# Mixture-of-experts stage: rows that carry their destination, results stored to the tokens' rows, one unrolled pipeline of all tiles

**Profiler page.** The page is one execution under the profiler, slowest core; times in us unless marked ns, Lnnn a source line. Parts: engine busy times, 40 slices in busy tenths (PEclk is TensorE's granted clock), DMA queues, the critical chain, the costliest instruction groups (busy, mean ns, idle before and its releaser), DMA issues. The chain is left out here.

```text
span 2759.7 us, 52928 instructions
## 1 busy us (share of the span) xinstructions
PE 2267.0 (82%) x14901; PEld 1102.2 (40%) x14901; DVE 1936.5 (70%) x3301; ACT 1723.6 (62%) x3924; POOL 1377.8 (50%) x1533
## 2 busy tenths in 40 slices
PE   2799999999989859898417999999999997789990
PEld 0222222222222349898402222222222223679890
DVE  7778778778778755556647878778788875655553
ACT  1477777777777616565204878778778874356560
POOL 3477777777776567725732212112212103577175
PEclk9699999999999969999755999999999998799995
DMA  5744354344434033323223543443543522233233
GB/s 147 216 114 99 81 132 105 86 101 123 98 81 99 21 121 108 105 86 88 80 68 78 138 99 95 129 100 86 132 105 83 140 56 94 72 100 115 66 110 104
DMA packets 325556, 280.05 MB, mean 101 GB/s; under 512 B 47312, under 2 KB 305704, under 8 KB 325416
## 3 DMA queue, kind: packets, MB, share of 16 engines
q1 hardware_dynamic: 302984, 240.74, 33.6%
q0 software_dynamic: 16384, 33.59, 4.1%
q10 hardware_dynamic: 6064, 4.33, 0.5%
HBM read 153.20 MB, written 123.42 MB: 100 GB/s over the span
## 5 line engine op out<-in xcount | busy, mean ns | idle before, releaser
L937 DVE TENSOR_REDUCE aa_row_max<-aa_a_ps 128x2 f32<-128x1024 f32 x512 | 602.1, 1220 | 182.6 <-PE aa_a_ps L602 174.8
L937 DVE TENSOR_REDUCE ab_row_max<-ab_a_ps 128x2 f32<-128x1024 f32 x512 | 602.0, 1220 | 177.1 <-PE ab_a_ps L602 173.3
L729 ACT ACTIVATE wide_space<-aa_b_ps 128x512 f32<-128x512 f32 x1024 | 575.4, 599 | 213.4 <-PE aa_b_ps L620 208.0
L729 ACT ACTIVATE wide_space<-ab_b_ps 128x512 f32<-128x512 f32 x1024 | 575.4, 599 | 184.0 <-PE ab_b_ps L620 163.9
L1716 ACT ACTIVATE f_hiddenT<-f_up_ps,wide_space 128x128 f32<-128x128 f32 x1192 | 341.1, 369 | 228.8 <-PE f_down_ps L1680 196.2
L828 POOL TENSOR_TENSOR wide_space<-wide_space,aa_band 128x576 f32<-128x576 f32 x256 | 360.8, 1409 | 189.7 <-ACT wide_space L729 189.5
L620 PE MATMUL ab_b_ps<-ab_q_stack,ab_k_stack 99*128 99x512 bf16 x1024 | 370.9, 396 | 63.9 <-ACT wide_space L729 41.9
L620 PE MATMUL aa_b_ps<-aa_q_stack,aa_k_stack 99*128 99x512 bf16 x1024 | 369.3, 395 | 55.1 <-ACT wide_space L729 30.4
L1670 PE MATMUL f_up_ps<-f_xsT,wide_space 128*128 128x128 f32 x2384 | 330.7, 283 | 32.6 <-DVE wide_space L1754 29.0
L1436 POOL DMA_INDIRECT sorted_dram<-rows_space,rt_slot_of x256 | 273.8, 1069 | 141.4 <-issue 76.3
L1670 PEld LDWEIGHTS f_up_ps<-f_xsT,wide_space 128*128 128x128 f32 x2384 | 298.3, 197 | 47.0 <-DVE wide_space L1754 31.3
(11 more groups left out here) (260 smaller groups left out, 2703.4 us busy)
## 6 DMA issues: line engine op xcount, KB each, us to landing
f_xs<-sorted_dram SPq DMA_DIRECT2D x298, 64.0 KB
results_dram<-f_ys SPq DMA_DIRECT2D x298, 64.0 KB
aa_q_parts_dram<-rows_space SPq DMA_DIRECT2D x48, 384.0 KB, 6.9
aa_k_stack<-aa_k_parts_dram SPq DMA_DIRECT2D x96, 192.0 KB
aa_q_stack<-aa_q_parts_dram SPq DMA_DIRECT2D x96, 192.0 KB
ab_q_parts_dram<-rows_space SPq DMA_DIRECT2D x48, 384.0 KB
ab_k_stack<-ab_k_parts_dram SPq DMA_DIRECT2D x96, 192.0 KB
ab_q_stack<-ab_q_parts_dram SPq DMA_DIRECT2D x96, 192.0 KB
```

What stands on the lines that cost most here:

```text
L729: nc.scalar.activation(probs[:, slot % (2 * GROUP), c, :], b_ps[:, c % 2, :], ACT.Exp).then_inc(exp_done, 1)
L937: nc.vector.reduce_max(by_head[:, GROUP * g + 2 * i:GROUP * g + 2 * i + 2, c], a_ps[:, 2 * i:2 * i + 2, :], AX.X).then_inc(max_taken, 1)
```

**Starting point.**

- time, median of 3 runs: 2760.07 us (2759.38 to 2760.45)
- the profiled execution: its own time, its span: 2761.39 us, 2759.7 us
- TensorE / VectorE / ScalarE / GpSimd busy in the span: 82% / 70% / 62% / 50%
- mean granted TensorE clock: 0.917 of full speed
- hardware DMA queue q1: bytes, share of 16 engines' span: 240.74 MB, 33.6%
- layer 1: last result of a tile written at: 1342.71 us + 0.29
- layer 1: statistics complete at: 1404.55 us + 1.32

**Reference program.**

```python
x = x + attn_a(layernorm(x))          # with a relative position bias
x = x + ffn(layernorm(x))
x = x + attn_b(layernorm(x))
x = x + ffn(layernorm(x))             # the same weights again

def ffn(x_flat):                      # 8192 tokens x 128
    probs = softmax(x_flat @ gate_w.T)                # 8 experts
    topk_probs, topk_idx = top_k(probs, 2)
    hidden = relu(x_flat @ w1[e] + b1[e])             # 128 -> 512
    all_out = hidden @ w2[e] + b2[e]                  # 512 -> 128
    return sum(all_out[topk_idx] * topk_probs)
```

**Patch.** A row of the sorted tensor has 130 words: 128 values and a word on either side. A scatter writes the values with one of the two words, which says where the token's result belongs (first or second choice); the other stays zero. The sorted tensors are three now, one a chunk, and are filled with zeros at the start of each layer's attention, where before two were filled once. After each tile VectorE takes the larger of the two words and of the number of a spare row as 128 destinations, and GpSimd stores the tile by indirect DMA to these rows. Results wait in a ring of 52 tiles. What was gathered is then read by plain DMA in 8 pieces of 8 token tiles, pieces 0 and 1 in steps 74 and 76, the others after the last step. All 149 tiles are one unrolled sequence; the routing of chunk 2 is done in steps 8 to 38 of it. Left out below are new constants (the numbers of rows), names of semaphores, most of the old lines (the listing above has them), and the same indices written without loop registers in TensorE's and ScalarE's steps.

```diff
-AHEAD = 5
-COMBINE_PARTS = 12
+AHEAD = 6
+XS_RING = 8
+YS_RING = 52
+ROW_WORDS = EMBD + 2
+RETURNS = 13
+PIECE = 8
-assert all(n % ZERO_ROWS for n in SLOT_TILES)
+ZERO_ROWS = 3
+ZERO_STORES = sum(1 + (n % ZERO_ROWS > 0) for n in SLOT_TILES)
 
...
+                    if s == -1:
+                        router.clear_sorted(sp, zeros)
...
+
+    def clear_sorted(self, sp, zeros):
+
+        sp.wait_ge(self.zeros_set, 1)
+        zeros = zeros.rearrange("p (o e) -> p o e", o=1)
+        for dram in self.xs_dram:
+            rows = dram.rearrange("(p s) e -> p (s e)", p=P)
+            size = ZERO_ROWS * ROW_WORDS
+            whole = rows.shape[1] // size * size
+            runs = rows[:, 0:whole].rearrange("p (n e) -> p n e", e=size)
+            sp.dma_start(runs, zeros.broadcast_to(list(runs.shape))).then_inc(self.zeros_stored, 16)
+            if whole < rows.shape[1]:
+                sp.dma_start(rows[:, whole:], zeros[:, 0, 0:rows.shape[1] - whole]).then_inc(self.zeros_stored, 16)
+
+    def mark_rows(self, dve, lo, hi):
+
+        places = self.tables.places[:, SLOT_START[-1]:].rearrange("p (t i) -> p t i", i=2)
+        self.nc.vector.tensor_copy(self.rows[:, lo:hi, 1 + EMBD:], places[:, lo:hi, 0:1])
+        self.nc.vector.tensor_copy(self.rows[:, lo:hi, 0:1], places[:, lo:hi, 1:2])
...
+            for i in range(2):
+                last = nc.vector.tensor_scalar(self.slot_of[:, i, span], self.slot_f[:, i, span], float(ROW_WORDS),
+                                               float(1 - i), ALU.mult, ALU.add)
+            last.then_inc(self.routed, 1)
             dve.wait_ge(self.routed, c + 1)
...
     def scatter(self, pool, c, first, end):
 
         for n in range(first, end):
             t, i = CHUNK_START[c] + n // 2, n % 2
+            part = slice(1, ROW_WORDS) if i == 0 else slice(0, ROW_WORDS - 1)
             self.nc.gpsimd.indirect_dma_start(
-                out=self.xs_dram[c % 2], in_=self.x_norm[:, t, :], in_offset=None,
-                out_offset=bass.IndirectOffsetOnAxis(ap=self.slot_of[:, i, t:t + 1], axis=0)
-            ).then_inc(self.scattered[c], 16)
+                out=self.xs_dram[c].rearrange("s (e o) -> (s e) o", o=1), in_=self.rows[:, t, part], in_offset=None,
+                out_offset=bass.IndirectOffsetOnAxis(ap=self.slot_of[:, i, t:t + 1], axis=0)).then_inc(self.scattered[c], 16)
...
-        xs_dram, ys_dram = rows_dram
+
+        total = SLOT_START[-1]
+
+        def chunk_of(n):
+
+            return sum(n >= start for start in SLOT_START[1:-1])
+
+        GROUPS_OF = [(n + RETURNS - 1) // RETURNS for n in SLOT_TILES]
+
+        def group_of(n):
+
+            c = chunk_of(n)
+            return sum(GROUPS_OF[:c]) + (n - SLOT_START[c]) // RETURNS
+
+        group_sizes = [0] * sum(GROUPS_OF)
+        for n in range(total):
+            group_sizes[group_of(n)] += 1
...
+        ROUTE_STEPS = {8: 0, 11: 1, 14: 2, 19: 3, 26: 4, 34: 5, 38: 6}
+        FIND_STEP, EXP_STEP, COUNT_STEP = 43, 9, 23
+        FETCH_STEPS = {74: 0, 76: 1}
+        COMBINE_STEP = 80
+        PIECES = ALL_TILES // PIECE
...
+        def tile_steps(step):
+
+            for s in range(-2, total + 1):
+                step(s, lambda ahead: 0 <= s + ahead < total)
...
+                def load(n):
+                    c, buffer = chunk_of(n), n % XS_RING
+                    tiles = router.xs_dram[c].rearrange("(s p) e -> s p e", p=P)
+                    if n == SLOT_START[c]:
+                        sp.wait_ge(scattered[c], 16 * 2 * CHUNK_TILES[c])
+                    wait(sp, ys_ready, n - XS_RING + 1)
+                    sp.dma_start(xs[:, buffer, :], tiles[n - SLOT_START[c]]).then_inc(xs_loaded[buffer], 16)
+
+                def fetch(j):
+
+                    c = piece_chunk(j)
+                    for g, size in enumerate(group_sizes):
+                        if sum(GROUPS_OF[:c]) <= g < sum(GROUPS_OF[:c + 1]):
+                            sp.wait_ge(returned[g], 16 * size)
+                    for before in range(CHUNKS):
+                        sp.wait_ge(scattered[before], 16 * 2 * CHUNK_TILES[before])
+                    wait(sp, combined, j - 3)
+                    for i in range(2):
+                        first = total + i * ALL_TILES + j * PIECE
+                        rows = results_dram[first * P:(first + PIECE) * P, :]
+                        sp.dma_start(returned_rows[:, j % 4, :, i * EMBD:(i + 1) * EMBD],
+                                     rows.rearrange("(t p) e -> p t e", p=P)).then_inc(pieces_loaded[j % 4], 16)
+
+                def step(s, on):
+                    if on(AHEAD) and s + AHEAD >= AHEAD - 2:
+                        load(s + AHEAD)
+                    if s in FETCH_STEPS:
+                        fetch(FETCH_STEPS[s])
+
+                for n in range(AHEAD - 2):
+                    load(n)
+                tile_steps(step)
+                for j in range(len(FETCH_STEPS), PIECES):
+                    fetch(j)
+                for g, size in enumerate(group_sizes):
+                    sp.wait_ge(returned[g], 16 * size)
-                    for c in range(CHUNKS):
-                        sp.wait_ge(combined, c + 1)
-                        span = slice(CHUNK_START[c], CHUNK_START[c + 1])
-                        sp.dma_start(out_tiles[:, span, :], x_sb[:, span, :]).then_inc(out_stored, 16)
-                    sp.wait_ge(out_stored, 16 * CHUNKS)
+                    for j in range(PIECES):
+                        sp.wait_ge(combined, j + 1)
+                        rows = slice(j * PIECE, (j + 1) * PIECE)
+                        sp.dma_start(out_tiles[:, rows, :], x_sb[:, rows, :]).then_inc(out_stored, 16)
+                    sp.wait_ge(out_stored, 16 * PIECES)
...
-                scatter(0, router.scatters)
-                scatter(1)
-                for c in range(CHUNKS):
-                    gather(c)
-                    if c + 2 < CHUNKS:
-                        scatter(c + 2)
+                def scatter(c, first, end):
+                    if first == 0 or c == 0:
+                        pool.wait_ge(router.x_normed, CHUNK_START[c + 1] // TILES)
+                        pool.wait_ge(router.routed, c + 1)
+                    router.scatter(pool, c, first, end)
+
+                def give_back(n):
+
+                    pool.wait_ge(ys_ready, n + 1)
+                    nc.gpsimd.indirect_dma_start(
+                        out=results_dram, in_=ys[:, n % YS_RING, :], in_offset=None,
+                        out_offset=bass.IndirectOffsetOnAxis(ap=return_to[:, n:n + 1], axis=0)
+                    ).then_inc(returned[group_of(n)], 16)
+
+                scatter(0, router.scatters, 2 * CHUNK_TILES[0])
+                scatter(1, 0, 2 * CHUNK_TILES[1])
+                for n in range(SLOT_START[1]):
+                    give_back(n)
+                done = SLOT_START[1]
+                for n in range(0, 2 * CHUNK_TILES[2], 2):
+                    scatter(2, n, n + 2)
+                    give_back(done)
+                    done += 1
+                for n in range(done, total):
+                    give_back(n)
...
-                        parity, buffer = number(c, -1)(s0) % 2, number(c, -1)(s0) % RING
-                        wait(dve, ys_stored[buffer], st.at(lambda s: 16 * ring_before(c, -1, buffer)(s)))
-                        dve.wait_ge(down_full, st.at(lambda s: number(c, -1)(s) + 1))
-                        nc.vector.tensor_tensor(ys[:, buffer, :], down_ps[:, parity, 0:EMBD],
-                                                w_now[:, buffer, spans["b2"]], ALU.add).then_inc(ys_ready, 1)
...
+                        n = s - 1
+                        parity, row = n % 2, xs[:, n % XS_RING, :]
+                        if n >= YS_RING:
+                            g = group_of(n - YS_RING)
+                            dve.wait_ge(returned[g], 16 * group_sizes[g])
+                        dve.wait_ge(down_full, s)
+                        nc.vector.scalar_tensor_tensor(return_to[:, n:n + 1], row[:, 0:1], tables.spare_rows[:, n:n + 1],
+                                                       row[:, 1 + EMBD:], ALU.max, ALU.max)
+                        nc.vector.tensor_tensor(ys[:, n % YS_RING, :], down_ps[:, parity, 0:EMBD],
+                                                w_now[:, n % RING, spans["b2"]], ALU.add).then_inc(ys_ready, 1)
...
+                def combine(j):
+
+                    rows = range(j * PIECE, (j + 1) * PIECE)
+                    dve.wait_ge(pieces_loaded[j % 4], 16 * 2 * (j // 4 + 1))
+                    for i in range(2):
+                        for t, n in enumerate(rows):
+                            last = nc.vector.scalar_tensor_tensor(
+                                x_sb[:, n, :], returned_rows[:, j % 4, t, i * EMBD:(i + 1) * EMBD],
+                                gates[:, i, n:n + 1], x_sb[:, n, :], ALU.mult, ALU.add)
+                        if i == 0:
```

(167 more changed lines are left out.)

119 lines of the change are left out of this document (54 added, 65 removed).

**Forecast.** TensorE was taken to set the pace in both expert stages, GpSimd beside it. Layer 2's end 2760, + 0 + 13 (layer 1) + 12 + 3 (zeros) = 2788, shaded to 2783 us; 2745 to 2815 in 8 of 10.

**After the run.** Run time went up by 0.88%.

The changed kernel takes 2783.88 us (median of 4 runs, 2780.59 to 2790.53), against 2760.26 us for the kernel before: ratio 1.0088, interval 1.0075 to 1.0100, so 0.9% slower.

The account below looks back on a forecast made before the run.

Parts of the forecast that it names:

- GpSimd's 87 issues after the scatters of chunk 1: Expert stage: 39 returns, 32 scatters, 16 returns at 1.38 us take 120 us, to 2582; TensorE stands still some 40 us.
- The last result was to come 33 us later: Second expert stage: after the pause, 2593 + 67 x 1.93 + 3 (low clock) = 2725 us, 33 later than before.
- Behind the last result: Expert stages' ends: layer 2, six pieces of additions 28 us and a store about 6; layer 1, with statistics, 42 + 1.
- The clearing in the second attention: Start of the second attention: writing 9.9 MB of zeros, some 38 us of queue time, partly hidden, costs 12 us.
- Longer zero stores in layer 1 cost 3 us: First layer: its zero stores get longer and add 3 us, given without a working.
- The stated way to the other side: GpSimd issues every 1.27 us, each pause ends 10 us sooner, zeros hide wholly: 2750 us; faster was given 0.2.

**Why the prediction was right in its sum and wrong in two of its terms.**

The forecast was 2783 us, the measurement 2783.88, so 0.9% slower than the kernel before (2760.26). The main cause is the one it named: in step 74 of an expert stage SyncE fetches returned results, and this fetch first waits until GpSimd has scattered the last chunk. It waits 38.7 us, the tile loads behind it wait too, and TensorE does nearly nothing meanwhile. With the fetches and the additions behind them moved 30 and 32 steps later the kernel took 2725.12 us, 59 less and 1.3% under the kernel before, which took 2763.94 us beside it; with the scatters alone moved ahead it took 2737.40 us. So this one misplaced wait is what makes the changed kernel the slower of the two.

Term by term:

- GpSimd's 87 issues after the scatters of chunk 1, at 1.38 us, were to end 48 us after SyncE reached step 74, with some 40 us of standstill. The gap between two results was 41.6 us in the first layer and 41.3 in the second, where 1.9 us is usual. The standstill was right, but two sizes inside it missed and cancelled. SyncE came to step 74 80 us after the last scatter of chunk 1, not 72, and waited there 38.7 us, not some 50; and TensorE had 6.5 us of work left when that wait began (2569.0 to 2575.5 us), where the forecast's figures leave it about 19.
- The last result was to come 33 us later within its stage. It came 37.5 us later (366.2 against 328.7 us from the stage's first tile, in both layers nearly the same). The pause gives 39.7 of this. Behind the pause the forecast had 67 tiles at 1.93 us and 3 us for a low clock, 132 us; in the second layer 70 more results followed the first one behind the pause, in 139.0 us. The steps that hold VectorE's additions are slower: 30 tiles from the 80th on took 2.24 us each in the first layer, with statistics, and 2.11 in the second, the others 1.90. With the additions moved 32 steps later the slow tiles moved with them.
- Behind the last result 35 us were forecast in layer 2 and 43 in layer 1. It was 30.9 (2788.8 less 2757.95) and 41.0 (1441.7 less 1400.7): an addition took 0.271 us on the average of 96 (26.03 / 96), not 0.293. Together the two expert stages lost 16.8 us, 13 were forecast.
- The clearing in the second attention was to cost 12 us. The first batch came 11.5 us later after the end of layer 1 (184.9 against 173.4); the same clearing alone, in the kernel before, cost 8.5 there and 7.1 us in the whole. In the two kernels with the fetches or the scatters moved it came 8.9 and 8.4 us later. Right in kind, and somewhat high.
- "Longer zero stores in layer 1 cost 3 us" failed. It was given without a working. The bytes grow from 7.2 to 9.9 MB, and in runs of 1560 bytes they also moved at 276 GB/s instead of 376, so about 36 us instead of 19 of a full queue; TensorE waited 11.1 us for a load behind them, and the first batch came 11.8 us later. The whole first attention took 20.4 us more in the profiled execution, but the rest of that is mostly scatter: it took 9.8 and 12.1 us more in the two kernels with the fetches or the scatters moved, whose code up to there is the same, and four traces of kernels with the old clearing end it anywhere from 981.1 to 990.3 us. So the term was 7 to 9 us too small in two traces and 17 in one.
- That the second attention's batches would stay as they were was assumed without being said, and it failed by as much the other way: 14 batches took 706.5 us instead of 726.1. In the kernel before ScalarE stopped five times for 2.6 to 3.1 us in that loop, and a packet of instructions was fetched in each stop. Forty idle copies, put ahead of that loop in its code, took the five stops and all 25 such packets of the loop away from the kernel before and brought 2735.49 us against 2764.82; 130 copies left both (2761.74).

So that the number hit is in good part luck. The terms added up to 28 us, 2788, and the forecast took 5 us off without a reason. The profiled execution, the slowest of the four, lost 29.1 us against the traced one of before, and the median lost 23.6. In these two traces +17 us missed in one attention and -20 us in the other, and they cancelled; the part that the reasoning was about, the expert stages, was 4 us off. The stated way to the other side (an issue every 1.27 us, zeros hidden, 2750) did not come: GpSimd's 86 steps from the last scatter of chunk 1 to that of chunk 2 took 1.36 us each, and the clearing delayed TensorE in both attentions.

One consequence: some 20 us of the comparison have nothing to do with the new scheme. The kernel before without its five stops (2735.49, one execution) is only about 10 us slower than the changed kernel with the fetches moved (2725.12). An engineer who had measured only totals would have credited the scheme with 39.

The Trainium skill, "Runtime: NRT & Kernel Launch", section "Instruction fetch mechanics", says that a taken branch whose target is not among the two pages of instructions held must wait for it to be fetched. The traces agree as far as they go: the loop over batches has six iterations, so five branches back, and there are five stops, 104 us apart, with five packets of instructions to each, and no such packet in the loops without stops. That the stop sits at such a branch, and which engine the packets are for, no run here shows.

**What to carry to other kernels.**

A wait put into an in-order queue holds everything behind it: before a fetch goes between the loads of a pipeline, work out from the rows of the slowest engine when its condition comes true, and put it later than that. Two ends of the same wait (the asker later, the giver earlier) are two experiments that confirm each other. And when one part of a change alters a stage that it does not touch, look for idle time "for nothing" on an engine, and for packets on the queues of instructions beside it, before crediting the change. A few dozen idle instructions can tell whether it is the code's place, in more than one number: 40 took the stops away here, 130 did not.

**What the runs showed of the hardware.**

- Forty or 130 idle instructions ahead of a later loop decided whether ScalarE stopped in it five times for about 3 us. The loop with the stops had 25 packets on an instruction queue, the loop without them none. Each stop made its batch 3.4 to 4.7 us longer: behind a standstill of 2.6 to 3.0 us TensorE was granted 0.50 of full speed (1.2 GHz) for some 3 to 6 us.
- Stores of zeros from SBUF to DRAM moved at 376 GB/s in runs of 2048 bytes and at 276 GB/s in runs of 1560 bytes, with the queue equally busy. Whether the length or the start of the runs decides was not separated.
- An indirect DMA of 128 rows was issued by GpSimd every 1.25 to 1.27 us where VectorE stood still, and every 1.39 to 1.50 us on the average where it worked beside it. Scatters of 516-byte rows, every second one starting at an odd word, took as long to issue as those of 512-byte rows (median 959 against 962 ns).
